# Decoder layer: the last four heads by token halves, and all feed-forward weight splits on GpSimd

**Trace summary.** The page is one execution under the profiler, slowest core; times in us unless marked ns, Lnnn a source line. Parts: engine busy times, 40 slices in busy tenths (PEclk is TensorE's granted clock), DMA queues, the critical chain, the costliest instruction groups (busy, mean ns, idle before and its releaser), DMA issues.

```text
span 141.8 us, 2171 instructions; the slowest of 8 cores (140.5 to 141.8 us)
## 1 busy us (share of the span) xinstructions
PE 128.2 (90%) x748; PEld 68.9 (49%) x748; DVE 99.2 (70%) x229; ACT 73.0 (51%) x110; POOL 64.3 (45%) x103
## 2 busy tenths in 40 slices
PE   6999999988899999999999999999979989999900
PEld 2234676755436433322332223326549954799900
DVE  2004576976898998989898974582843939999782
ACT  3017604163267789797779776844073026663030
POOL 6899491544709624256570600000245001999230
PEclk9999999999999999999999999999999999999996
DMA  4549940232232321992000000000000000000003
GB/s 123 156 145 227 299 136 0 74 106 82 96 111 99 107 103 27 295 306 34 0 5 0 0 0 0 5 0 0 0 0 5 2 0 0 0 5 0 0 0 148
DMA packets 8968, 9.55 MB, mean 67 GB/s; under 512 B 2237, under 2 KB 7613, under 8 KB 8958
## 3 DMA queue, kind: packets, MB, share of 16 engines
q1 hardware_dynamic: 8526, 9.09, 21.4%
q10 hardware_dynamic: 432, 0.33, 1.0%
HBM read 5.94 MB, written 0.52 MB: 46 GB/s over the span
## 4 chain that ended last, share of the span: by engine, by line
PE 70%; DVE 18%; ACT 5%; issue 3%; POOL 2%; POOLq 1%; DVEq 0%
PE ps L1232 10%; PE ps L1191 8%; PE ps L1363 8%; PE ps L1220 8%; DVE nm L830 7%; PE ps L1385 7%; PE ps L1059 5%; PE ps L1038 3%; PE ps L1044 2%; PE ps L1075 2%; DVE stats L742 2%; PE ps L1126 2%; PE ps L1256 2%; PE ps L1132 2%; PE ps L1375 2%
## 5 line engine op out<-in xcount | busy, mean ns | idle before, releaser
L830 DVE TENSOR_REDUCE nm<-ps 128x1 f32<-128x512 f32 x64 | 40.7, 685 | 5.1 <-PE ps L1191 5.1
L679 ACT ACTIVATE prob<-ps 128x1024 f32<-128x1024 f32 x32 | 32.1, 1022 | 8.8 <-PE ps L1220 8.3
L1191 PE MATMUL ps<-KS,QS 96*128 96x512 bf16 x64 | 21.9, 381 | 1.9 <-ACT QS L596 1.0
L1220 PE MATMUL ps<-QS,KS 99*128 99x512 bf16 x64 | 18.8, 380 | 0.0
L574 POOL TENSOR_TENSOR hid_part<-prob,hid_part 128x512 fp32r<-128x512 f32 x7 | 11.9, 1737 | 11.5 <-ACT hid_part L596 11.5
L1232 PE MATMUL ps<-prob,V 128*32 128x512 f32 x128 | 16.8, 604 | 0.0
L1191 PEld LDWEIGHTS ps<-KS,QS 96*128 96x128 bf16 x64 | 6.1, 96 | 18.3 <-DVE nm L830 12.0
L468 POOL TENSOR_TENSOR rstd<-vareps,half 128x2 f32<-128x2 f32 x4 | 2.8, 695 | 26.0 <-DVE vareps L748 25.9
L1385 PE MATMUL ps<-w_out_part,hid_part 128*128 128x256 f32 x96 | 12.5, 289 | 0.0
L1363 PE MATMUL ps<-x2T_part,w_i_part 128*128 128x256 f32 (+1 forms) x72 | 12.5, 327 | 0.0
L1385 PEld LDWEIGHTS ps<-w_out_part,hid_part 128*128 128x128 f32 x96 | 12.0, 189 | 0.3
(11 more groups left out here) (192 smaller groups left out, 212.0 us busy)
## 6 DMA issues: line engine op xcount, KB each, us to landing
KS<-k_part SPq DMA_DIRECT2D x24, 64.0 KB, 2.6
QS<-q_part SPq DMA_DIRECT2D x18, 64.0 KB, 2.6
w_i<-in_ffn_WiT SPq DMA_DIRECT2D x1, 1024.0 KB, 6.8
w_out<-in_ffn_WoT SPq DMA_DIRECT2D x1, 1024.0 KB, 10.3
xT<-in_xT SPq DMA_DIRECT2D x2, 256.0 KB, 4.4
ctxT<-in_ctxT SPq DMA_DIRECT2D x1, 512.0 KB, 4.9
x<-in_x SPq DMA_DIRECT2D x1, 512.0 KB, 8.3
out<-x SPq DMA_DIRECT2D x2, 256.0 KB, 2.1
```

What stands on the lines that cost most here:

```text
L679: nc.scalar.activation(prob[:, u % PROBS, 2 * i:2 * i + 2, :], ps[:, SC[p % 2]:SC[p % 2] + 2, :], ACT.Exp, scale=SCALE).then_inc(exp_done, 1)
L830: nc.vector.reduce_max(nm[:, g % 2, t, j:j + 1], ps[:, RING_BANK["max", n], :], AX_X, negate=True)\
L1191: nc.tensor.matmul(ps[:, bank, :], QS[0:ROWS, slot(g, j), chunk(t)], KS[0:ROWS, slot(g, j), :], start=True, stop=True).then_inc(mx_done, 1)
L1220: last = nc.tensor.matmul(ps[:, SC[p % 2] + a, :], KS[0:MROWS, head, chunk(kt)], QS[0:MROWS, head, :], start=True, stop=True)
```

**Starting point.**

| | before |
|---|---|
| median of 3 runs | 144.08 us (143.97 to 144.33) |
| the profiled execution | 143.97 us |
| its span on the slowest core | 141.8 us (all cores 140.5 to 141.8) |
| granted clock of the cores | 0.985 to 0.994 |
| TensorE busy in the span | 128.2 us, 90% |
| VectorE busy | 99.2 us, 70% |
| ScalarE busy | 73.0 us, 51% |
| GpSimd busy | 64.3 us, 45% |
| share of the chain that ended last, by engine | TensorE 70%, VectorE 18%, ScalarE 5% |

**Reference program.**

```python
x = _layernorm(x + linear_attention(x))                 # 16 heads, elu + 1 feature maps
# cross attention with ctx, 16 heads of 16:
q, k, v = split_heads(x @ Wq.T + bq), split_heads(ctx @ Wk.T + bk), split_heads(ctx @ Wv.T + bv)
scores = jnp.einsum('bhqd,bhkd->bhqk', q, k) / np.sqrt(16)
attn = jax.nn.softmax(scores, axis=-1)
out = jnp.einsum('bhqk,bhkd->bhqd', attn, v)
x = _layernorm(x + out.transpose(0, 2, 1, 3).reshape(B, S, 256) @ Wo.T + bo)
# feed-forward, F = 1024: four experts share Wi and Wo, each adds a low-rank term; top 2 of 4
h = jax.nn.relu((x @ Wi.T)[:, :, None, :] + lora)
x = _layernorm(x + jnp.einsum('bse,bsed->bsd', w, h @ Wo.T))
```

**Change tried.** The last four heads (pairs 24 to 31) are computed one half of the tokens after the other: a pair is now two heads, 256 keys and 256 queries, and the second half group's scores come from pair 26 instead of 28. The results of the two halves stand in two banks, are copied by VectorE (first half) and ScalarE (second half), and are transposed and normalised one after the other. The transposes of the last maxima move from pair 25 to pair 24, those of group 1's output from 26 to 25, the first columns of the output from 28 to 26, those of group 2's output from 31 to 27, and VectorE's copy of group 2 from 29 to 27. All eight weight pieces are split by GpSimd, two behind each `split_max`. In the feed-forward the first partial product comes ahead of the second set of transposes.

```diff
-LAST_ROWS = 25
+LAST_ROWS = 24
-OUT_AFTER = (15, 26, 31, None)
-COLUMNS_AFTER = 28
+OUT_AFTER = (15, 25)
+LAST_GROUP = 24
+COLUMNS_AFTER = 26
...
+        def last_place(p):
+            q = p - LAST_GROUP
+            return q // 4, q // 2 % 2, q % 2
...
-            for i, (raw, high, low, arrived) in enumerate(PIECES[:POOL_PIECES]):
-                if i in (0, 1, 3, 4):
-                    split_max((3, 4, None, 5, 6)[i])
+            for i, (raw, high, low, arrived) in enumerate(PIECES):
+                if i % 2 == 0:
+                    split_max(3 + i // 2)
...
-            for h in range(2):
-                copy(O[:, (NG - 1) % 2, tokens(h)], ps[:, VALUE_BANK[NG - 1], tokens(h)]).then_inc(last_o, 1)
-            for h in range(2):
-                act.wait_ge(last_aT, h + 1)
-                copy(att2T[:, 1, tokens(h)], ps[:, LAST_BANK[h], tokens(h)]).then_inc(last_aT_ready, 1)
+            for p in range(LAST_GROUP, PAIRS):
+                h, i, m = last_place(p)
+                first = ((NG - 1) * KT + 2 * m) % PROBS
+                act.wait_ge(pv_done, (NG - 1) * KT + 2 * m + 2 - PROBS)
+                act.wait_ge(sc_done, p + 1)
+                nc.scalar.activation(prob[:, first:first + 2, 2 * i:2 * i + 2, tokens(h)],
+                                     ps[:, SC[p % 2]:SC[p % 2] + 2, :].rearrange("p k (j t) -> p k j t", j=2), ACT.Exp,
+                                     scale=SCALE).then_inc(exp_done, 1)
+            act.wait_ge(pv_done, LAST_VALUES)
+            copy(O[:, (NG - 1) % 2, tokens(1)], ps[:, LAST_BANK[1], tokens(0)]).then_inc(last_o_act, 1)
+            act.wait_ge(last_aT, 2)
+            copy(att2T[:, 1, tokens(1)], ps[:, LAST_BANK[1], tokens(1)]).then_inc(last_aT_act, 1)
...
-                    if p == 8 * g + 13:
+                    if p == (13, 21, 27)[g]:
                         out_copy(g)
-                if p == 30:
-                    for i, (raw, high, low, arrived) in enumerate(PIECES[POOL_PIECES:]):
-                        dve.wait_ge(arrived, 16)
-                        nc.vector.tensor_copy(high, raw).then_inc(w_rest_hi, 1)
-                        dve.wait_ge(w_rest_hi, i + 1)
-                        nc.vector.tensor_tensor(low, raw, high.bitcast(F32), ALU.subtract).then_inc(w_rest_lo, 1)
...
+            def last_scores(p):
+                h, i, m = last_place(p)
+                pe.wait_ge(rows_ready, 2 * (NG - 1) + i + 1)
+                pe.wait_ge(exp_done, p - 1)
+                for k in range(2):
+                    for a in range(2):
+                        head = slot(NG - 1, 2 * i + a)
+                        last = nc.tensor.matmul(ps[:, SC[p % 2] + k, tokens(a)], KS[0:MROWS, head, chunk(2 * m + k)],
+                                                QS[0:MROWS, head, tokens(h)], start=True, stop=True)
+                last.then_inc(sc_done, 1)
+            def last_values(h, m):
+                bank = LAST_BANK[h]
...
+                pe.wait_ge(exp_done, LAST_GROUP + 4 * h + m + 3)
+                for kt in (2 * m, 2 * m + 1):
+                    for j in range(GH):
+                        last = nc.tensor.matmul(ps[32 * j:32 * j + 32, bank, tokens(0)], V[:, kt, GH * (NG - 1) + j, :],
+                                                prob[:, ((NG - 1) * KT + kt) % PROBS, j, tokens(h)], start=(kt == 0),
+                                                stop=(kt == KT - 1), skip_group_check=True)
+                    last.then_inc(pv_done, 1)
...
+            for p in range(LAST_GROUP, PAIRS):
+                last_scores(p)
+                if p < LAST_GROUP + 3:
+                    values(9 + p - LAST_GROUP)
+                if p == LAST_ROWS:
+                    max_rows(HALVES - 1)
+                if p == OUT_AFTER[1]:
+                    out_rows(1)
                 if p == COLUMNS_AFTER:
                     att2_columns(0)
+                if p == 27:
+                    out_rows(2)
+                if p == 28:
+                    last_values(0, 0)
+                if p == 29:
+                    last_values(0, 1)
+                if p == 30:
+                    last_out_rows(0)
+                if p == 31:
+                    last_values(1, 0)
+                    last_att2_columns(0)
+            last_values(1, 1)
...
             project_out(0, 0)
-            last_out_rows(0)
             last_out_rows(1)
             project_out(0, 1)
-            last_att2_columns(0)
-            project_out(0, 2)
+            project_out(1, 0)
             last_att2_columns(1)
-            for j in range(NT // 2):
-                project_out(1, j)
-            project_out(0, 3)
+            project_out(1, 1)
             for j in range(NT // 2, NT):
+                project_out(0, j)
                 project_out(1, j)
...
             columns(0)
             keep_warm(0, 2)
+            pe.wait_ge(x2T_hi, 1)
+            up(0, (0,), (0, 1))
             columns(1)
-            pe.wait_ge(x2T_hi, 1)
-            for f in range(2):
-                up(f, (0,), (0, 1))
+            up(1, (0,), (0, 1))
```

More of the change, by code:

```diff
@@ L79, in decoder_layer @@
     KT = T // P
-    UNITS = NG * KT
-    PAIRS = 2 * UNITS
+    PAIRS = 2 * NG * KT
     TILES = NG * GH * NT
@@ L273, in decoder_layer @@
         last_o, last_oT, last_att2 = sem("last_o"), sem("last_oT"), sem("last_att2")
-        last_aT, last_aT_ready = sem("last_aT"), sem("last_aT_ready")
-        w_hi, w_lo, w_rest_hi, w_rest_lo = sem("w_hi"), sem("w_lo"), sem("w_rest_hi"), sem("w_rest_lo")
+        last_aT = sem("last_aT")
+        last_o_act, last_aT_act, last_aT_dve = sem("last_o_act"), sem("last_aT_act"), sem("last_aT_dve")
+        w_hi, w_lo = sem("w_hi"), sem("w_lo")
         x2_act, x2_dve = sem("x2_act"), sem("x2_dve")
@@ L288, in decoder_layer @@
         res_3 = sem("res_3")
-        X2T_BANK = (OB, MX[1])
-        LAST_BANK = (SC[0], SC[1] + 1)
+        X2T_BANK = (MB, MX[1])
+        LAST_BANK = (MB, OB)
         HALVES = 2 * NG
@@ L313, in place @@
             return k // 2, k % 2, kt
+        def last_place(p):
+            q = p - LAST_GROUP
+            return q // 4, q // 2 % 2, q % 2
+        LAST_VALUES = (NG - 1) * KT + 2 * KT
         AT_ONCE = (0, HALVES - 1)
@@ L345, in decoder_layer @@
         RING_BANK = {what: RING[at % len(RING)] if at < LONG else RING[at % 2] for at, what in enumerate(RING_ORDER)}
-        VALUE_BANK = (OB,) * (NG - 1) + (MB,)
         SETUP_IDENT, SETUP_MASK, SETUP_PICK, SETUP_V, SETUP_K, SETUP_LORA, SETUP_ALL = 4, 7, 16, 17, 18, 22, 27
@@ L353, in decoder_layer @@
                   for i in range(0, C * F, 512)]
-        POOL_PIECES = 5
         block = ctx.enter_context(nc.Block())
@@ L672, in _ @@
             V_copy(0)
-            for p in range(PAIRS):
+            for p in range(LAST_GROUP):
                 g, i, kt = place(p)
@@ L685, in _ @@
                     V_copy(1)
-            act.wait_ge(pv_done, UNITS)
-            act.wait_ge(oT_done, NG - 2)
-            for h in range(2):
-                copy(O[:, (NG - 1) % 2, tokens(h)], ps[:, VALUE_BANK[NG - 1], tokens(h)]).then_inc(last_o, 1)
-            for h in range(2):
-                act.wait_ge(last_aT, h + 1)
-                copy(att2T[:, 1, tokens(h)], ps[:, LAST_BANK[h], tokens(h)]).then_inc(last_aT_ready, 1)
+            for p in range(LAST_GROUP, PAIRS):
[10 more added lines that the diff above has]
+            copy(att2T[:, 1, tokens(1)], ps[:, LAST_BANK[1], tokens(1)]).then_inc(last_aT_act, 1)
             act.wait_ge(shift_ready[1], 1)
@@ L915, in _ @@
                     nc.vector.tensor_copy(att2T[:, 0, :], ps[:, RING_BANK["columns", 0], :]).then_inc(a2T_ready, 1)
-                for g in range(NG - 1):
+                for g in range(NG - 2):
                     if p == OUT_AFTER[g]:
@@ L919, in _ @@
                         normalise(g, RING_BANK["out", g], slice(0, NT), g + 1, att2_ready)
-            for h in range(2):
-                dve.wait_ge(last_oT, h + 1)
-                normalise(NG - 1, LAST_BANK[h], slice(2 * h, 2 * h + 2), NG + h, last_att2)
+            dve.wait_ge(oT_done, NG - 1)
+            normalise(NG - 2, OB, slice(0, NT), NG - 1, att2_ready)
+            dve.wait_ge(pv_done, LAST_VALUES - KT)
+            nc.vector.tensor_copy(O[:, (NG - 1) % 2, tokens(0)], ps[:, LAST_BANK[0], tokens(0)]).then_inc(last_o, 1)
+            dve.wait_ge(last_oT, 1)
+            normalise(NG - 1, LAST_BANK[0], slice(0, 2), NG, last_att2)
+            dve.wait_ge(last_aT, 1)
+            nc.vector.tensor_copy(att2T[:, 1, tokens(0)], ps[:, LAST_BANK[0], tokens(0)]).then_inc(last_aT_dve, 1)
+            dve.wait_ge(last_oT, 2)
+            normalise(NG - 1, LAST_BANK[1], slice(2, 4), NG + 1, last_att2)
             dve.wait_ge(x1b_ready, 1)
@@ L1209, in maxima @@
                         max_rows(ROWS_AFTER_TILE[n])
+            def last_scores(p):
[10 more added lines that the diff above has]
+                bank = LAST_BANK[h]
+                if m == 0:
```

(44 more changed lines are left out.)

**Forecast.** The prediction took TensorE as the limit where the change acts; -0.43 + 0.3 + 0.4 + 1.0 + 0.3 gave about +1.5 us, and it forecast 145.4 us, range 144.3 to 146.4 us.

**Outcome.** Slower: a run takes 1.8% more time than it did.

| | before | after |
|---|---|---|
| median | 144.03 us (143.79 to 144.33, 4 runs) | 146.55 us (146.39 to 146.71, 4 runs) |
| ratio | | 1.0181, 95% interval 1.0163 to 1.0199 |
| spans of the cores | 140.5 to 141.8 us | 142.9 to 144.7 us |
| TensorE busy in the span | 128.2 us, 90% | 129.4 us, 89% |
| VectorE busy | 99.2 us | 97.1 us |

The kernel became 2.5 us slower. The cores differ by 1 to 2 us in when they reach the first row maxima, so single times of two traces can't be subtracted. The distance between two instructions on the same core can: on all eight cores of a kernel it agrees to within 0.03 us, unless a transfer is late.

The account below looks back on a forecast made before the run.

Parts of the forecast that it names:

- What bounds the stretch: From the last transposed maxima to the first residual TensorE is the limit; taking three weight splits from VectorE frees unneeded time.
- The wait ahead of group 2's transposes: Between transposes of output columns and group 2, two VectorE copies take 1.4 us with handovers; scores fill 0.45: hole 1.0 us.
- The scores that lost their place in a wait: Pair 25's scores, run before while VectorE split the last maxima, now run after the maxima's transposes: 0.4 us added.
- Smaller instructions: Half-size scores and values in the last heads cover the same columns with more instructions: estimated 0.3 us more.
- The exponential and the copy: Second half's values wait for an exponential just issued, the first half's transposes for a copy: 0.3 us added.
- the product moved behind the first residual: One product with the output weights leaves TensorE's work ahead of the first residual, moving where VectorE's norm limits: -0.43 us.
- The sum for the attention: TensorE's work and holes up to the first residual: -0.43 + 0.3 + 0.4 + 1.0 + 0.3 = about +1.5 us.
- The step that failed: In the feed-forward, the moved partial product starts when the transposes did, and brings nothing.
- The range: Whole kernel: 144.3 to 146.4 us around a forecast of 145.4 us, slower.

**Why the prediction was right in its direction and wrong in its size.**

The main cause of the 2.5 us is the order in which TensorE and VectorE take their work around the last eight pairs and at the start of the feed-forward, not the token halves and not the splits on GpSimd. With three orders put back (VectorE's copy of group 2 ahead of that of the output columns, the transposes of the last maxima behind the scores of pair 25, the second transposes of the feed-forward ahead of its first partial product) and everything else of the change kept, the kernel took 144.34 us against 144.21 us of the kernel before on the same chip (ratio 1.0004). Below, "the attention's end" is the stretch from VectorE's last split of maxima to the first residual of the second norm, which grew from 15.50 to 17.34 us, and "the gate's stretch" the one from there to the first gate logits, which grew from 8.50 to 9.01 us.

- **What bounds the stretch.** The prediction said that TensorE bounds the attention's end, that freeing VectorE of three weight splits brings nothing, and that the part up to the last maxima keeps its length. All three held: that part took 42.92 us before and after, and with the splits moved alone the kernel took 144.15 us against 144.16 us. The way to read this is the one of the Trainium skill, "Perfetto Trace Analysis", section "Optimization Strategy": take the engine that binds in this regime, find the gaps between its slices and the semaphore behind each. Here the trace agrees, with gaps of 0.94, 0.71 and 0.38 us.
- **The wait ahead of group 2's transposes**, put at 1.0 us: two copies by VectorE, 0.69 and 0.68 us, stand between two sets of transposes that TensorE takes one pair apart. The trace of the changed kernel has 0.94 us of idle there. The prediction had this right. With the two copies exchanged alone the attention's end was 1.15 us shorter, more than the idle time, as the transposes then also overlapped the end of the scores.
- **The scores that lost their place in a wait**, put at 0.4 us. TensorE's wait for the last split of maxima grew from 0.17 to 0.71 us, by 0.54 us: the mechanism was right, the size a little small. With the maxima's transposes alone moved behind these scores the attention's end was 0.68 us shorter; the rest of that is a gain that the kernel before didn't have, as the float32 values then began 1.04 us after VectorE's cast, where they had begun 1.79 us after it before and after the change.
- **Smaller instructions**, put at 0.3 us more: the rows don't show this cause. Sixteen instructions of 256 columns took 1.07 us, like eight of 512, and four scores of 256 columns took 0.60 us, like two of 512. The Trainium skill, "TensorE: Matmul & The Clock Gate", in the section "Wait — 56ns, not 53.3ns?", puts the fixed cost of a matmul at the full clock at about 2.5 ns, by which eight more would cost an estimated 0.02 us; the trace agrees, with the same 1.07 us to within 0.01 us. Yet TensorE's busy time in the attention's end stayed at 15.3 us although a product of 0.43 us had left it, so some 0.4 us did come in. Half of it, 0.21 us, went again when VectorE's two copies were exchanged: a stall also takes away the overlap of two neighbouring steps. The other 0.2 us may be due to the halves or to the steps' new places; the runs don't assign them. With the three orders put back the busy time was 14.96 us, but 0.15 us of that saving is the gain named under the scores.
- **The exponential and the copy**, put at 0.3 us: the exponential's wait is 0.38 us. It is the one new hole that remained when the orders were put back, and the product moved behind the first residual (0.43 us) pays for it.
- **The sum for the attention** has terms of -0.43, 0.3, 0.4, 1.0 and 0.3 us, 1.57 us in all, written down as about 1.5; the attention's end grew by 1.84 us. TensorE's idle time there grew by 1.86 us, where the three holes were put at 1.7 us, and its busy time by -0.02 us, where the sum had -0.13 us. That the second came so near is in part luck, since half of what came in was the overlap lost to a stall and not the smaller instructions.
- **The step that failed** is the last one: that the partial product moved ahead of the second transposes in the feed-forward "brings nothing", because it could start when they did. It costs 0.50 us. It starts only after ScalarE's copy, after 0.26 us of idle on TensorE, and 5.61 us behind the first residual; that is only 0.12 us later than the transposes had started, but they now come behind it and start at 6.18 us in place of 5.49 us. Then only one partial product is left to cover ScalarE's copy of them, and the gate's product stops in its middle, taking 1.01 us in place of 0.66 us. With the old order put back in the changed kernel the gate's stretch went from 9.01 to 8.51 us; with the new order alone in the kernel before it went from 8.50 to 9.02 us. The prediction asked when the moved product can start, and not what the copies that hang on the delayed transposes would hold up.
- **The range.** 1.84 and 0.51 us on top of 144.03 us give 146.4 us, the range's upper end. The forecast of 145.4 us had nothing for the feed-forward, and lay below its own sum, 144.08 + 1.57 = 145.65 us; with the half microsecond the sum would have been some 146.15 us. The measured 146.55 us is some 0.2 us above what the two stretches explain. In the profiled execution the slowest core reached its first split of maxima 0.46 us later than the slowest before (41.83 against 41.37 us). The latest core of each profiled execution of the six other kernels, whose work up to there is the same, reached it between 41.06 and 41.61 us, so part of the rest may be the spread of the loads at the start; the runs don't show it, and it stays open.

**What to carry to other kernels.**

When an engine that takes its work in a fixed order is the limit, moving an operation earlier is not free: ask of each moved operation what it waits for at its new place, what used to run in the wait at its old place, and what the operations that it pushes back will start on other engines. Two operations that feed the same second engine need its two times, not one, between them; here exchanging two copies of 0.7 us was worth 1.15 us. A stall costs more than its idle time where it also ends an overlap: here 1.15 us for 0.94 us of idle. And compare stretches core by core between two instructions: they agreed to within 0.03 us, where the intervals of the times of whole executions were 0.4 to 1.1 us wide.

**What the runs showed that was not expected.**

GpSimd's second piece between two splits of maxima has a price, when the weights come late. In the kernel with the three orders put back, the first weight matrix reached core 4 only at 62.27 us; its two pieces held GpSimd until 66.1 us, and the next split of maxima came behind them:

```profile
62.27 0.61 POOL L561 CAST w_i_part<-w_i 128x512 fp32r<-128x512 f32 x1 [3.18 <-DMA w_i<-in_ffn_WiT]
...
64.17 0.61 POOL L561 CAST w_i_part<-w_i 128x512 fp32r<-128x512 f32 x1
...
66.07 0.19 POOL L530 CAST nm_part<-nm 128x8 bf16<-128x8 f32 x1
```

TensorE waited for it ahead of the transposes of these maxima:

```profile
67.24 0.39 PE L1213 MATMUL ps<-identb,nm_part 128*3 128x128 bf16 x8 [1.48 <-POOL nm_part L536]
```

The stretch from the first to the last split of maxima on VectorE took 44.05 us on this core, against 42.93 us on the median core, and it became the slowest core of its execution (142.5 us, the next 141.9 us). Five of the profiled kernels had all weight splits on GpSimd beside the changed one; in each of them one core at least was over 42.92 us there by 0.1 to 1.1 us; in the kernel before, in the changed kernel and in that with the feed-forward's order alone none. With one piece there before, a matrix that came at 61.78 us on one core held nothing up; with two pieces, in the kernel with the two copies exchanged, one that came at 61.78 us held its core up by 0.09 us. How often this decides the slowest core was not measured: moving the splits alone left the time at a ratio of 0.9997.
